# The end of a mixture of experts written out per engine, with four attention maxima moved into its last tiles

## The diff under test

`tiles_and_steps` is gone. Every engine runs the 16 tiles, then a `tail()` with the remaining pieces in an order written out for that engine, and then the steps from -4 on. In tiles 12 to 15 one maximum each (steps' maxima 0 to 3) is computed after the hidden product of expert 2 and read after the gate product of expert 3. These four and the first transposed maxima live in PSUM bank 7, so the projected tile has one bank where it had two. The last two experts' products of the last tile are added on VectorE, and not on GpSimd. Maxima lead by 12 steps where they led by 14, and their transposes by 7 where they led by 8. An exponential of one column is put into ScalarE's tail. The arithmetic pieces (`mixes_back`, `query`, `project`, `second_back` and their like) are those of the tiles, named.

```diff
-        h_bank, mt_bank, q_bank, y2_bank = banks[0:4], banks[4], banks[5], banks[6:8]
+        h_bank, mt_bank, q_bank, y2_bank = banks[0:4], banks[4], banks[5], banks[6]
-        LEAD_MAX, LEAD_SHIFT, LAG_PV, LAG_Y, LAG_YT, LAG_FINISH = 14, 8, 5, 8, 10, 11
+        LEAD_MAX, LEAD_SHIFT, LAG_PV, LAG_Y, LAG_YT, LAG_FINISH = 12, 7, 5, 8, 10, 11
-        def tiles_and_steps(tile, step, last):
-            for r in range(NT):
-                tile(0, r)
-            for n in range(LAG_Q):
-                for s in LEADING[n]:
-                    step(0, s)
-                tile(0, NT + n)
-            for s in range(LEADING[-1].stop, last):
-                step(0, s)
+        AT_MAXIMUM, AT_MAXIMUM_READ = 2, 3
+        BEFORE_TAIL, AFTER_TAIL = -LEAD_MAX + 4, -LEAD_MAX + 8
+        def max_home(s):
+            return yt_bank if s < 4 else max_bank[s % 2]
+        def shift_home(b, s):
+            return yt_bank if group(b, s) == 0 else shift_bank
+        def maximum_at(r):
+            return NT - 4 <= r < NT
 # TensorE, in tile()
+                        if maximum_at(r) and e == AT_MAXIMUM:
+                            step(0, r - NT + 4 - LEAD_MAX)
 # TensorE
+                def project(t):
+                    pe.wait_ge(mix_t_read, t + 1)
+                    wait(pe, x2_ready, t)
...
+                def tail():
+                    second_back(NT - 3)
+                    step(0, BEFORE_TAIL)
+                    query(B - 2)
+                    mixes_back(NT - 1)
+                    step(0, BEFORE_TAIL + 1)
+                    project(NT - 1)
+                    step(0, BEFORE_TAIL + 2)
+                    second_back(NT - 2)
+                    step(0, BEFORE_TAIL + 3)
+                    second_back(NT - 1)
+                    query(B - 1)
 # TensorE, in maximum()
-                            pe.wait_ge(glu_ready, NT * E)
+                        if s in (4, 5):
+                            pe.wait_ge(glu_ready, NT * E + s - 5)
 # ScalarE
+                def tail():
+                    second_out(NT - 3)
+                    query_high(B - 2)
+                    mixes_out(NT - 1)
+                    nc.scalar.activation(y_inv[:, 0, 0, 0:1], ident[:, 0:1], ACT.Exp)
+                    for s in range(BEFORE_TAIL, AFTER_TAIL):
+                        step(0, s)
+                    second_out(NT - 2)
+                    second_out(NT - 1)
+                    query_high(B - 1)
 # VectorE, in tile()
+                            if maximum_at(r) and e == AT_MAXIMUM_READ:
+                                step(0, r - NT + 4 - LEAD_MAX)
...
+                    if has(k, r - 1) and r < NT - 1:
+                        add_experts(r - 1)
+                        spread(r - 1)
 # VectorE
+                def tail():
+                    dve.wait_ge(glu_ready, NT * E)
+                    nc.vector.tensor_tensor(glu[:, E - 2, :], glu[:, E - 2, :], glu[:, E - 1, :], ALU.add).then_inc(last_mixed, 1)
+                    add_experts(NT - 2)
+                    dve.wait_ge(last_mixed, 1)
+                    dve.wait_ge(mixed, (NT - 1) * MIXES + 3)
+                    nc.vector.tensor_tensor(mix[:, (NT - 1) % 2, :], mix[:, (NT - 1) % 2, :], glu[:, E - 2, :],
+                                            ALU.add).then_inc(last_mixed, 1)
+                    spread(NT - 2)
+                    step(0, BEFORE_TAIL)
+                    query_low(B - 2)
+                    add_experts(NT - 1)
+                    spread(NT - 1)
+                    normal(NT - 2)
+                    step(0, BEFORE_TAIL + 1)
+                    normal(NT - 1)
+                    step(0, BEFORE_TAIL + 2)
+                    step(0, BEFORE_TAIL + 3)
+                    query_low(B - 1)
 # GpSimd
+                        if r < NT - 1:
+                            for e in (6, 7):
...
+                def tail():
+                    power(NT - 2)
+                    for s in range(BEFORE_TAIL, BEFORE_TAIL + 3):
+                        step(0, s)
+                    power(NT - 1)
+                    step(0, BEFORE_TAIL + 3)
 # on every engine
-                tiles_and_steps(tile, step, ...)
+                for r in range(NT):
+                    tile(0, r)
+                tail()
+                for s in range(AFTER_TAIL, ...):
+                    step(0, s)
```

More of the change, by code:

```diff
@@ L1029, in cross_ffn_network @@
         q_placed = [sem("q_placed_even"), sem("q_placed_odd")]
-        x2_seen, st2, mv2, var2_ready, rs2, z2_ready, z2t_done, z2t_read = (
-            sem(n) for n in ("x2_seen", "st2", "mv2", "var2_ready", "rs2", "z2_ready", "z2t_done", "z2t_read"))
-        w6 = sem("w6")
+        x2_seen, spread_2, var2_ready, rs2, z2_ready, z2t_done, z2t_read = (
+            sem(n) for n in ("x2_seen", "spread_2", "var2_ready", "rs2", "z2_ready", "z2t_done", "z2t_read"))
+        w6, last_mixed = sem("w6"), sem("last_mixed")
         MIXES, MIXED_BY = 5, (1, 1, 1, 1, 2, 2, 4, 5)
@@ L1103, in cross_ffn_network @@
         PEELED = 14
-        LEADING = (range(-14, -10), range(-10, -6), range(-6, -2), range(-2, 0))
         WEIGHT_SCALES_AT = (3, 5, 7, 9, 11)
-        def tiles_and_steps(tile, step, last):
-            for r in range(NT):
-                tile(0, r)
-            for n in range(LAG_Q):
-                for s in LEADING[n]:
-                    step(0, s)
-                tile(0, NT + n)
-            for s in range(LEADING[-1].stop, last):
-                step(0, s)
+        AT_MAXIMUM, AT_MAXIMUM_READ = 2, 3
[6 more added lines that the diff above has]
+            return NT - 4 <= r < NT
         def group(b, s):
@@ L1184, in tile @@
-                            last.then_inc(mix_t_done, 1)
+                            mixes_back(r - 1)
                         if queries_at(k, r) and e == AT_QUERIES:
[L1186 to L1189, removed]
+                            query((r - LAG_Q) // 2)
@@ L1190, in tile @@
                         if has(k, r - 1) and e == AT_PROJECT:
[L1191 to L1196, removed]
@@ L1197, in tile @@
-                        if has(k, r - LAG_Z2T) and e == AT_Z2T:
[L1198 to L1202, removed]
+                            project(r - 1)
+                        if has(k, r - LAG_Z2T) and e == AT_Z2T:
+                            second_back(r - LAG_Z2T)
@@ new lines, in mixes_back @@
+                def mixes_back(t):
+                    if t < NT - 1:
+                        pe.wait_ge(mixed, (t + 1) * MIXES)
+                    else:
+                        pe.wait_ge(last_mixed, 2)
+                    wait(pe, mix_t_read, t)
+                    for c in range(HF // P):
+                        last = nc.tensor.transpose(mt_bank[:, P * c:P * c + P],
+                                                   mix[:, t % 2, P * c:P * c + P], ident[:, :])
+                    last.then_inc(mix_t_done, 1)
@@ new lines, in query @@
+                def query(n):
+                    wait(pe, q_lo_ready, n)
+                    pe.wait_ge(z2t_read, 2 * n + 2)
+                    nc.tensor.matmul(q_bank[:, 0:S], q_arr[:, :], z2_t[:, S * n:S * n + S], start=True,
+                                     stop=True).then_inc(q_done, 1)
+                def project(t):
+                    pe.wait_ge(mix_t_read, t + 1)
+                    wait(pe, x2_ready, t)
+                    for c in range(HF // P):
+                        last = nc.tensor.matmul(y2_bank[:, 0:D], mix_t[:, t % 2, c, :], fwo_t[:, c, :],
+                                                start=(c == 0), stop=(c == HF // P - 1))
+                    last.then_inc(y2_done, 1)
@@ new lines, in second_back @@
+                def second_back(t):
+                    pe.wait_ge(z2_ready, t + 1)
+                    wait(pe, q_lo_ready, t // 2)
+                    wait(pe, z2t_read, t)
+                    nc.tensor.transpose(q_bank[:, S:S + P], z2[:, t % 2, :], ident[:, :]).then_inc(z2t_done, 1)
+                def tail():
[10 more added lines that the diff above has]
+                    query(B - 1)
@@ L1209, in maximum @@
                             pe.wait_ge(k_placed, 192)
-                            pe.wait_ge(glu_ready, NT * E)
+                        if s in (4, 5):
+                            pe.wait_ge(glu_ready, NT * E + s - 5)
                         if s % H1 == 0:
                             pe.wait_ge(q_placed[s // H1 % 2], 192 * (s // (2 * H1) + 1))
-                        wait(pe, max1_read, s - 1)
-                    last = nc.tensor.matmul(max_bank[s % 2][:, S * q:S * q + S], q_mix[rows, g, at + P * q:at + P * q + P],
+                        wait(pe, max1_read, s if s < 4 else s - 1)
+                    last = nc.tensor.matmul(max_home(s)[:, S * q:S * q + S], q_mix[rows, g, at + P * q:at + P * q + P],
                                             k_mask[rows, s % 2, g, at:at + S], start=True, stop=True)
@@ L1221, in shift @@
                     wait(pe, shift1_read, group(b, s))
```

(102 more changed lines are left out.)

## What the kernel has to compute

```python
x = x + _L0_xattn_ref(_layernorm(x), ctx_768, ...)
x = x + _L0_ffn_ref(_layernorm(x), ...)     # mixture of 8 experts, top 2   <- its end is changed
x = x + _L1_xattn_ref(_layernorm(x), ctx_768, ...)                        # <- its start is changed
x = x + _L1_ffn_ref(_layernorm(x), ...)

def _L0_ffn_ref(x, ...):          # for each expert e
    h = x @ W1[e].T + b1[e];  a, b = split(h, 2)
    out += (a * sigmoid(b) @ Wo.T + bo) * comb[..., e]

def _L1_xattn_ref(x, xf, ...):    # 16 heads of 8, 8 batches of 256 tokens, layer norms inside
    att = q @ k.T / sqrt(8);  w = softmax(att);  y = w @ v
```

## The kernel as it stood

| | |
|---|---|
| median of three runs | 586.09 us |
| the profiled execution: time, span | 589.03 us, 587.3 us |
| TensorE (PE) busy | 508.8 us, 87% |
| VectorE (DVE) busy | 471.3 us, 80% |
| ScalarE (ACT) busy | 405.9 us, 69% |
| GpSimd (POOL) busy | 314.1 us, 53% |
| mean granted TensorE clock | 0.92 of full |

### Profiler output for the unedited kernel

One profiled execution on the slowest core, in us unless ns is written; L12 is line 12 of the kernel. 1 busy time (PEld: TensorE's weight loads), 2 busy tenths in 40 slices (PEclk: granted clock), 3 DMA queues, 4 the chain that ended last, 5 costly groups with the idle time before them and its releaser, 6 DMA issues. The chain is left out here.

```text
span 587.3 us, 15587 instructions
## 1 busy us (share of the span) xinstructions
PE 508.8 (87%) x5609; PEld 326.6 (56%) x5610; DVE 471.3 (80%) x1154; ACT 405.9 (69%) x867; POOL 314.1 (53%) x380
## 2 busy tenths in 40 slices
PE   2786999999999996899973899999979999999623
PEld 2343788888888885888951345555523333333313
DVE  1996899999999993467656878888877999997777
ACT  3682899999999996346663355655616888888843
POOL 1631788888888888445210388888853111113121
PEclk9895999999999999699995999999956999999776
DMA  9100000000012110000000530000000000000001
GB/s 216 39 0 1 7 6 3 8 4 18 20 50 67 51 48 15 2 1 1 2 0 6 64 41 15 15 18 17 19 5 10 12 10 2 3 3 2 0 1 73
DMA packets 13695, 12.84 MB, mean 22 GB/s; under 512 B 5099, under 2 KB 11254, under 8 KB 13398
## 3 DMA queue, kind: packets, MB, share of 16 engines
q1 hardware_dynamic: 13622, 11.88, 8.6%
HBM read 7.55 MB, written 1.05 MB: 15 GB/s over the span
## 5 line engine op out<-in xcount | busy, mean ns | idle before, releaser
L473 POOL TENSOR_TENSOR p_lo<-p,p_hi 128x512 f16<-128x512 f32 x128 | 147.8, 1157 | 38.1 <-ACT p L445 33.4
L1553 DVE TENSOR_REDUCE neg_max<-wide 128x2 f32<-128x512 f32 x128 | 84.2, 684 | 4.2 <-PE wide L1214 2.3
L1394 ACT ACTIVATE arena_v<-wide 128x512 f32<-128x512 f32 x128 | 76.3, 599 | 15.2 <-PE wide L1234 12.7
L443 ACT ACTIVATE p_hi<-wide 128x512 f16<-128x512 f32 x128 | 76.5, 597 | 12.0 <-PE wide L392 7.9
L487 DVE TENSOR_REDUCE neg_max<-wide 128x4 f16<-128x1024 f32 x64 | 78.3, 1224 | 5.3 <-PE wide L370 1.0
L1366 ACT ACTIVATE arena_v<-wide 128x256 f32<-128x256 f32 x128 | 49.0, 384 | 44.4 <-PE wide L1176 30.8
L445 ACT ACTIVATE p<-wide 128x512 f32<-128x512 f32 x128 | 77.0, 602 | 0.0
L1515 DVE SCALAR_TENSOR_TENSOR arena_o<-arena_v,gate,wide 128x256 f32<-128x256 f32 x128 | 59.4, 479 | 13.6 <-ACT arena_v L1366 9.1
L411 PE MATMUL wide<-arena_v,p_hi 128*128 128x65 f16 x512 | 54.7, 195 | 4.3 <-POOL p_lo L473 4.1
L1214 PE MATMUL wide<-arena_o,arena_v 64*128 64x256 f16 x256 | 53.3, 296 | 3.7 <-DVE neg_max L1553 3.1
L1174 PE MATMUL wide<-arena_v,zt_halves 128*128 128x512 f16 x128 | 49.5, 387 | 7.6 <-PEq L706 4.6
(11 more groups left out here) (294 smaller groups left out, 1350.5 us busy)
## 6 DMA issues: line engine op xcount, KB each, us to landing
shift_rows<-neg_max_t SPq DMA_DIRECT2D x128, 0.5 KB
arena_v<-in_f_w SPq DMA_DIRECT2D x8, 256.0 KB, 3.0
arena_o<-ctx_halves SPq DMA_DIRECT2D x12, 128.0 KB
arena_v<-arena_o SPq DMA_DIRECT2D x96, 16.0 KB
xres<-in_x SPq DMA_DIRECT2D x1, 1024.0 KB, 8.8
out<-xres SPq DMA_DIRECT2D x4, 256.0 KB, 2.2
arena_o<-in_ctx_t SPq DMA_DIRECT2D x1, 768.0 KB, 6.0
arena_v<-in_ctx_tok SPq DMA_DIRECT2D x4, 192.0 KB, 2.5
```

Of the source, the lines that this page charges most:

```text
L443: nc.scalar.activation(p_hi[:, s % RING, cols], score_bank[s % 2][:, cols], ACT.Exp, scale=SCALE0)
L473: nc.gpsimd.tensor_tensor(p_lo[:, s % RING, cols], p32[:, s % 2, cols], p_hi[:, s % RING, cols], ALU.subtract).then_inc(lo_ready, 1)
L1394: nc.scalar.activation(p1[:, s % RING1, :], score_bank[s % 2][:, :], ACT.Exp, scale=SCALE1).then_inc(p1_ready, 1)
L1553: nc.vector.tensor_reduce(neg_max1[:, g, QT * j:QT * j + QT], max_bank[s % 2][:, :].rearrange("p (q k) -> p q k", q=QT), AX.X, ALU.max, ne ...
```

## On the chip

Run time went up by 17.5%.

| | before | after |
|---|---|---|
| median | 586.55 us (4 runs) | 688.52 us (687.73 to 692.69, 4 runs) |
| ratio | | 1.1748, 95% interval 1.1685 to 1.181 |
| profiled span | 587.3 us | 691.0 us |
| mean granted TensorE clock of that run | 0.92 | 0.791 |
| PE busy | 508.8 us | 615.9 us |

A forecast was written before the change was run, and what follows sets the result against it. It took TensorE to bound the mixture (87.1 of 90 us), no engine to be full in the stretch after, and VectorE nearly full in attention: 586.1 - 4.3 + 1.0 + 0.2 = 583.0, with the clock 582.5 us, range 578.5 to 586.0.

The forecast's parts named there:

- The stretch between the mixture and the first score: Last gate product to first score: 12 to 13 us instead of 16.7, 4 to 4.5 us saved.
- 0.68 us for each reading of a maximum that VectorE is spared: Between last gate product and first score: about six readings instead of twelve, 4.1 us less on VectorE, some of it hidden.
- The price in the mixture's last tiles: Last four tiles: each maximum costs TensorE two pairs of small matmuls and VectorE 0.68 us; 1 us given back.
- starting two maxima behind: Attention, VectorE nearly full: fewer maxima in hand at the first score costs 0.2 us at the end.
- The way to the other side that it named: Attention: turned maxima share a step with a value product, shift has a step less; 0.2 us per group, 6.4 us, near 589.
- The clock was forecast to come back sooner: Start of the attention: dense work starts sooner, so the clock may return sooner and give half a microsecond more.

## Looking back

### Why the prediction was wrong

The main cause first. The lead of 12 steps, a multiple of four, makes the score matmul and the maximum matmul of one step work on the same 64 of TensorE's 128 rows. They ran at the same time before, and now run one after the other, and in this form the loop is left at half of TensorE's clock (0.50) from its beginning to its end. With the lead alone put back to 14 in the changed kernel the time is 583.69 us, against 688.52 with 12; the kernel before with nothing but the leads of 12 and 7 takes 693.67.

- **The stretch between the mixture and the first score: right in direction, the saving sized too low.** The forecast was 12 to 13 us from the last gate product to the first score, where it had been 16.7. With the change it is 10.3 us, and with the lead back at 14 it is 12.2 us (425.9 to 438.06). That it shrinks by 0.68 us for each reading of a maximum that VectorE is spared is not borne out: from twelve readings to ten, with the old tail and leads of 12 and 7, it fell from 16.7 to 12.3 us, with eight (lead back at 14) it is 12.2, with six 10.3.
- **The price in the mixture's last tiles: 1 us forecast, 1.7 us measured**, from the start of the first gate product to that of the last: 102.2 and 102.3 us in the two traces with the old tiles, 103.8 to 103.9 in the six with the new. A term of the sum that was sized too low. With the lead back at 14 these two terms make 4.5 less 1.7, 2.8 us saved, and the kernel was 3.0 us faster than before (583.69 against 586.65).
- **The attention: here the prediction failed.** It said that starting two maxima behind costs 0.2 us, since VectorE is nearly full and reads the same number in all. It priced the lead by VectorE's readings alone and put its effect on TensorE at nothing, although the lead decides which matmuls share rows. From first score to last the attention went from 98.4 us to 204.0, with score and maximum 0.2 us apart, one after the other, and the clock at 0.50. The pairs were there to be seen in the trace before: score and maximum start at 480.67 and 480.68. The index of the rows in the code, `s % 4 // 2`, says on what that rests.
- **The way to the other side that it named did not happen.** It feared that the turned maxima, sharing a step with a value product and leading by 7, would add 0.2 us to each group, to 589. With leads of 14 and 7 a group takes 3.0 us as before. TensorE waited for no such row in the slow loop either.
- **The clock was forecast to come back sooner, since the dense work starts sooner. It did not come back in the loop at all.** A dense record was not enough: TensorE is recorded busy for 190.00 of 190.00 us at 0.50. With 32 full-array matmuls put ahead of the loop the clock was full when the scores began, and fell within 3.1 us. With the lead back at 14 the clock did come back sooner, about 446 us on the profile's axis where it had been 452.

The 102 us divide roughly. With a lead of 13, where two of four pairs are in series, the same group of four steps takes 5.84 us at the half clock and 3.33 us at the full one, against 3.0 with no pair in series. The other two pairs would add two times 0.22 us at the full clock (a pair is two scores and two maxima, and in series each starts 0.11 us after the last there), so all four in series make about 3.8: an estimate from these rows of 0.8 us a group, 25 us over 32 groups. The measured group is 6.69 us; the 2.9 us between are the clock, and over the 29 or so groups that had run at the full clock before they are some 85 us. The two estimates add up to 110 where the loop grew by 105.6. So the series is the cause, and by these estimates most of its price comes by way of the clock; no run held the loop at the full clock with all four pairs in series.

The Trainium skill's page TensorEngine Tiling (Array Packing), section Tiling Modes, Key Properties, says that different tiles of the array can load and multiply in parallel; the trace agrees, 0.01 us between the starts on different halves and 0.2 us on the same half. The Trainium skill's page TensorE: Matmul & The Clock Gate, section The HAM clock gate, says that activity releases the throttle and that the clock follows how busy TensorE has been. Read by the busy time of the profile, that rule would give this loop the full clock; it stood at 0.50 with 190.00 of 190.00 us recorded busy, and here the measurement decides.

Why the clock stays down stays open: with overlapped pairs it came back after about 8 to 9.5 us, with half of the pairs overlapped after 40 us, and in series not in 200 us. Two extra full-array matmuls in each step did not bring it back either, and no run tells why.

### What to carry to other kernels

When two streams of half-height matmuls are interleaved, the distance between them decides whether they share rows: check each change of a lead against the index that picks the partitions, and look in the trace for pairs that start together. A loop that is bound by TensorE can lose twice by one index, once by the series and once by the clock; so read the granted clock of the stretch before the busy share. Put such an index back by itself before judging the rest of a reordering: here the rest was a small gain (583.69 us with the lead of 14, against 586.65).

### What the runs showed of the hardware that was not expected

- A loop whose scores and maxima are half-height matmuls in series, without a gap in TensorE's record (190.00 of 190.00 us busy), was left at the 1.2 GHz level (0.50) for some 200 us. Given the 2.4 GHz level by 32 full-array matmuls ahead of it, it lost it within 3.1 us of the first score, in a stretch where TensorE was busy for 3.46 of 4.00 us.
- The same loop with half of its pairs overlapped stayed at the lower level for 40 us and then rose by itself, with the same work in each group: 5.84 us a group, then 3.33.
- At the half clock, a 64-row matmul after a 128-row one of as many columns starts 0.33 us after it, and a 128-row one after a 64-row one 0.35 us, where a 64-row one follows another after 0.21. The Trainium skill's page TensorEngine Tiling (Array Packing), section Tiling Modes, Key Properties, says that a change of the tiling mode drains TensorE; this trace agrees, with 0.12 and 0.14 us more at each change, though no run tells how much of it is the drain.
